# Deriving x on TensorE from the loaded transposed x, with a new load order and new engine orders, in a four-layer graph network

**Trace summary.** How to read it: one execution, slowest core, us unless ns; L and a number is a source line. 1 busy time by engine, 2 the same in 40 slices (tenths; PEclk the granted TensorE clock), 3 DMA queues, 4 the chain that set the end, 5 groups by cost and what they waited for, 6 DMA issues and landing times.

```text
span 131.8 us, 2219 instructions; the slowest of 8 cores (128.1 to 131.8 us)
## 1 busy us (share of the span) xinstructions
PE 109.8 (83%) x729; PEld 67.3 (51%) x729; DVE 95.5 (72%) x284; ACT 81.7 (62%) x179; POOL 70.8 (54%) x119
## 2 busy tenths in 40 slices
PE   0976999899869999999959679699999999999120
PEld 0916744665337544644635147578984548553000
DVE  4005957999999998898699928853392729986992
ACT  0059679980577987688485495577778655353802
POOL 6048974999167039833733418898769634400000
PEclk9999999999999999999999999999999999999955
DMA  2898999930000000000000000000000000000022
GB/s 53 195 290 262 339 321 362 304 152 2 0 2 0 0 5 0 0 0 0 0 5 2 0 0 0 0 5 0 0 5 0 0 0 0 2 5 0 4 78 80
DMA packets 4716, 8.15 MB, mean 62 GB/s; under 512 B 320, under 2 KB 2624, under 8 KB 4576
## 3 DMA queue, kind: packets, MB, share of 16 engines
q1 hardware_dynamic: 4704, 8.00, 19.8%
HBM read 7.48 MB, written 0.52 MB: 61 GB/s over the span
## 4 chain that ended last, share of the span: by engine, by line
PE 63%; DVE 14%; ACT 7%; DMA 5%; issue 4%; POOL 3%; SPq 1%; DVEq 0%; POOLq 0%; ACTq 0%
PE psum L1374 19%; PE psum L1369 6%; PE psum L1370 6%; PE psum L1364 5%; DMA const_sb<-in_consts_dram 5%; PE psum L1365 4%; PE psum L1413 3%; PE psum L1434 3%; DVE stats L1023 3%; PE psum L1360 2%; PE psum L1359 2%; PE psum L1358 2%; PE psum L1387 2%; ACT pair_hi L614 1%; PE psum L1764 1%
## 5 line engine op out<-in xcount | busy, mean ns | idle before, releaser
L383 POOL TENSOR_TENSOR w_lo<-w_raw,w_hi 128x544 f16<-128x544 f32 (+4 forms) x9 | 12.1, 1349 | 11.3 <-ACT w_raw L614 11.3
L383 POOL TENSOR_TENSOR a_lo<-a_in,a_hi 128x512 f16<-128x512 f32 x8 | 10.2, 1271 | 7.2 <-ACT a_hi L614 7.2
L1370 PE MATMUL psum<-h_hi,w_lo 128*128 128x256 f16 (+1 forms) x52 | 11.7, 272 | 0.0
L1369 PE MATMUL psum<-h_hi,w_hi 128*128 128x256 f16 (+1 forms) x52 | 11.7, 273 | 0.0
L614 ACT ACTIVATE pair_hi<-psum 128x256 f16<-128x256 f32 (+1 forms) x15 | 6.8, 477 | 7.0 <-PE psum L1374 5.8
L1364 PE MATMUL psum<-at_hi,pair_hi 128*128 128x512 f16 x24 | 9.1, 380 | 0.7 <-ACT pair_hi L742 0.5
L1374 PE MATMUL psum<-at_hi,pair_lo 128*128 128x512 f16 x32 | 9.2, 379 | 0.0
L1212 DVE SCALAR_TENSOR_TENSOR a_in<-psum,at_in 128x512 f32<-128x512 f32 x8 | 5.4, 687 | 5.2 <-ACT psum L830 5.0
L1365 PE MATMUL psum<-at_lo,pair_hi 128*128 128x512 f16 x24 | 9.1, 379 | 0.0
L1091 DVE TENSOR_REDUCE row<-psum 128x128 f32<-128x896 f32 x8 | 8.7, 1084 | 0.2
L728 ACT ACTIVATE pair_hi<-row,shift,rstd 128x128 f16<-128x128 f32 x16 | 6.6, 482 | 3.0 <-DVE shift L1066 3.0
(11 more groups left out here) (249 smaller groups left out, 370.3 us busy)
## 6 DMA issues: line engine op xcount, KB each, us to landing
w_raw<-in_weights_dram SPq DMA_DIRECT2D x1, 2050.0 KB, 15.2
at_in<-in_adjT_dram SPq DMA_DIRECT2D x4, 512.0 KB, 10.2
a_in<-in_adj_dram SPq DMA_DIRECT2D x2, 512.0 KB, 11.6
bias_sb<-in_biases_dram SPq DMA_DIRECT2D x1, 578.0 KB, 11.7
row<-in_x_dram SPq DMA_DIRECT2D x2, 256.0 KB, 11.0
out_dram<-row SPq DMA_DIRECT2D x4, 128.0 KB, 1.9
w_raw<-in_weights_dram SPq DMA_DIRECT2D x1, 448.0 KB, 10.9
row<-in_xT_dram SPq DMA_DIRECT2D x1, 256.0 KB, 12.6
```

The source lines that it names most:

```text
L383: return nc.gpsimd.tensor_tensor(dst, src, hi, ALU.subtract)
L1369: nc.tensor.matmul(dst, weights[0], hi, start=start, stop=False)
L1370: nc.tensor.matmul(dst, weights[1], hi, start=False, stop=False)
```

**Old kernel.**

| what | us |
|---|---|
| time, median of 3 runs | 134.19 (133.79 to 134.37) |
| the profiled execution, its own time | 133.57 |
| its span on the slowest core | 131.8 (8 cores: 128.1 to 131.8) |
| PE busy | 109.8 (83%) |
| DVE busy | 95.5 (72%) |
| ACT busy | 81.7 (62%) |
| POOL busy | 70.8 (54%) |

**Task.**

```python
def _L0_gnn_ref(features, A1, A2, W, W_edges, b):        # A1 = A2 = adj, N = 512, F = OUT = 128
    A_fwd = [A1, A2, shifted]                            # shifted: the identity rolled by one row
    A_list = A_fwd + [jnp.swapaxes(a, 1, 2) for a in A_fwd] + [eye]
    A = jnp.stack(A_list, axis=0)
    HW = jnp.einsum('bnf,rfo->rbno', features, W[:, :F]) + jnp.einsum('rd,rdo->ro', W_edges, W[:, F:])[:, None, None, :]
    AHW = jnp.einsum('rbnm,rbmo->rbno', A, HW)
    return jnp.max(AHW, axis=0) + b

x = _layernorm(x + _L0_gnn_ref(x, adj, adj, ...))   # x: 16 x 512 x 128, adj: 16 x 512 x 512, f32
x = _layernorm(x + _L1_gnn_ref(x, adj, ...))        # two graph convolutions with leaky relu, and a skip one
x = _layernorm(x + _L2_gnn_ref(x, adj, ...))        # aggregation, then a 128-256-128 perceptron
x = _layernorm(x + _L3_gnn_ref(x, ones, ...))       # 17-tap convolution, exp(-distance) message passing, GRU
```

**Change tried.** x is no longer loaded. Both graphs load xT, and TensorE transposes it into a PSUM bank (`x_src`); ScalarE takes `hi` from there and also copies x to SBUF (`x_copy`), VectorE takes `lo` (`x_lo`, now for both graphs). The constants are loaded first, and the list of loads has a new order. The edge terms go to banks 0 and 1 of graph 0 instead of two banks of graph 1, so the transposes of `adjT` no longer wait for `rel_rows_done`, and the adjacency products do. The `lo` part of the relation weights goes from GpSimd (after a scaling pass on ScalarE) to one VectorE instruction. ScalarE's list has one more activation at its end, a Tanh of one column. The lists of all engines are reordered, in the later layers too; those parts are cut here.

```diff
-        graph[0].a_src, graph[0].xT_src = psum[:, 4:8], graph[0].bank[2]
-        graph[1].a_src, graph[1].xT_src = graph[1].a_in, graph[1].xT_in
+        graph[0].a_src, graph[0].x_src = psum[:, 4:8], graph[0].bank[2].rearrange("p (t c) -> p t c", t=T)
+        graph[1].a_src, graph[1].x_src = graph[1].a_in, graph[1].bank[3].rearrange("p (t c) -> p t c", t=T)
...
-                (edges_load, 0), (edges_load, 1), (at_load, 0, 0), (consts_load,), (at_load, 0, 1), (x_load, 0),
-                (w_rel_load,), (w_gcn_load,), (biases_load,), (a_load, 1, 0), (at_load, 1, 0), (x_load, 1),
-                (at_load, 1, 1), (xT_load, 1), (a_load, 1, 1), (w_back_load,), (result_store, 0, 0),
-                (result_store, 0, 1), (result_store, 1, 0), (result_store, 1, 1)])
+                (consts_load,), (edges_load, 0), (edges_load, 1), (xT_load, 0), (at_load, 0, 0), (at_load, 0, 1),
+                (a_load, 1, 0), (w_rel_load,), (biases_load,), (w_gcn_load,), (xT_load, 1), (a_load, 1, 1),
+                (at_load, 1, 0), (at_load, 1, 1), (w_back_load,), (result_store, 0, 0), (result_store, 0, 1),
+                (result_store, 1, 0), (result_store, 1, 1)])
...
             def x_hi(g):
-                act.wait_ge(x_loaded[g], 16)
-                hi_from(graph[g].x[0], graph[g].x_in, SX).then_inc(s["x_hi_done"], 1)
+                act.wait_ge(s["x_psum"], g + 1)
+                hi_from(graph[g].x[0], graph[g].x_src, SX).then_inc(s["x_hi_done"], 1)
+
+            def x_copy(g):
+                act.wait_ge(x_lo_done[g], 1)
+                hi_from(graph[g].x_in, graph[g].x_src, 1.0).then_inc(s["x_copied"], 1)
...
-            def w_rel_scaled():
-
-                act.wait_ge(s["w_rel_hi_done"], 1)
-                hi_from(w_raw[:, 0:NRELW], w_raw[:, 0:NRELW], SW).then_inc(s["w_rel_scaled"], 1)
...
-                (relation_rows,), (at_hi, 0, 0), (at_hi, 0, 1), (x_hi, 0), (a_hi, 0, 0), (xT_hi, 0), (w_rel_hi,),
-                (a_hi, 0, 1), (ax_hi, 0), (w_rel_scaled,), (sum_rows, 0), (a_hi, 1, 0), (bias_rows,), (atx_hi, 0),
...
+                (xT_hi, 0), (relation_rows,), (x_hi, 0), (at_hi, 0, 0), (at_hi, 0, 1), (a_hi, 0, 0), (a_hi, 0, 1),
+                (w_rel_hi,), (a_hi, 1, 0), (x_copy, 0), (bias_rows,), (sum_rows, 0), (ax_hi, 0), (atx_hi, 0),
...
+                (gru_reset, 1, 1), (gru_update, 1), (gru_cand, 1, 0), (gru_cand, 1, 1), (result_first, 0),
+                (result_rest, 0), (result_first, 1), (result_rest, 1), (tables,)])
...
+            def w_rel_lo():
+                dve.wait_ge(s["w_rel_hi_done"], 1)
+                lo_from(w_lo[:, 0:NRELW], w_raw[:, 0:NRELW], w_hi[:, 0:NRELW], SW).then_inc(s["w_rel_lo_done"], 1)
...
-                    nc.tensor.matmul(graph[1].bank[2 + r // 4][:, (r % 4) * C:(r % 4 + 1) * C], edge_f_sb[:, r],
+                    nc.tensor.matmul(graph[0].bank[r // 4][:, (r % 4) * C:(r % 4 + 1) * C], edge_f_sb[:, r],
...
             def transpose_at(half):
 
                 b = graph[0]
                 pe.wait_ge(at_loaded[0][half], 16)
                 pe.wait_ge(s["consts_loaded"], 16)
-                pe.wait_ge(s["rel_rows_done"], 1)
...
-                (edge_terms,), (warm_up, 1), (warm_up, 4), (transpose_at, 0), (transpose_at, 1), (warm_up, 2),
-                (transpose_x,), (adjacency_x, 0, 0), (adjacency_x, 0, 1), (warm_up, 3), (adjacency_x_lo, 0, 0),
...
+                (warm_up, 1), (warm_up, 4), (warm_up, 2), (edge_terms,), (transpose_x, 0), (warm_up, 2), (warm_up, 3),
+                (warm_up, 1), (warm_up, 2), (transpose_at, 0), (warm_up, 2), (transpose_at, 1), (adjacency_x, 0, 0),
+                (adjacency_x, 0, 1), (adjacencyT_x, 0, 0), (adjacency_x_lo, 0, 0), (adjacencyT_x, 0, 1),
```

More of the change, by code:

```diff
@@ L165, in adj_resnorm @@
         zeros = sb("zeros", [P, N], F16)
+        first_use = sb("first_use", [P, 1])
         psum = ctx.enter_context(nc.psum_tensor("psum", [P, 4 * GRAPHS, N], F32))
@@ L366, in _ @@
         def _(pool):
-            steps, x_scaled_at = [0], []
+            steps = [0]
             def step(ins):
@@ L458, in xT_lo_last @@
                 lo_part(last.xT[1], last.xT_in, last.xT[0]).then_inc(xT_lo_done[GRAPHS - 1], 1)
[L460 to L470, removed]
             def gin_diagonal():
@@ L508, in x_and_bias @@
             def x_and_bias(g):
[L509 to L511 removed]
+                pool.wait_ge(s["x_copied"], g + 1)
                 pool.wait_ge(s["biases_loaded"], 16)
@@ L598, in _ @@
             run([
[L599 to L606, removed]
+                (idents,), (constants,), (vectors,), (x_and_bias, 0), (gcn_fold,), (xT_lo_last,), (w_gcn_lo,),
+                (weights_lo, 0), (x_and_bias, 1), (weights_lo, 1), (last_biases,), (weights_lo, 2), (weights_lo, 3),
+                (gin_diagonal,), (weights_lo, 4), (hidden_lo_first, 0), (weights_lo, 5), (sums_of_taps, 0),
+                (weights_lo, 6), (features, 0), (hidden_lo_first, 1), (sums_of_taps, 1), (tap_sums_lo, 0),
+                (h1_sum, 0), (h1_lo, 0), (h1_sum_lo, 0), (tap_sums_lo, 1), (features, 1), (x3T_and_shift, 0),
+                (h1_sum, 1), (kernel_lo, 0, 0), (h1_lo, 1), (kernel_lo, 0, 1), (kernel_lo, 0, 2), (x3T_and_shift, 1),
+                (h1_sum_lo, 1), (kernel_lo, 0, 3), (kernel_lo, 1, 0), (kernel_lo, 1, 1), (kernel_lo, 1, 2),
+                (kernel_lo, 1, 3)])
         @block.scalar
@@ L621, in adjacency, with tables @@
                 return ins
+            def tables():
+                act.wait_ge(s["zeros_done"], 1)
+                nc.scalar.activation(first_use[:], zeros[:, 0:1], ACT.Tanh)
             def at_hi(g, half):
@@ L636, in x_hi @@
             def x_hi(g):
-                act.wait_ge(x_loaded[g], 16)
-                hi_from(graph[g].x[0], graph[g].x_in, SX).then_inc(s["x_hi_done"], 1)
-            def xT_hi(g):
[L641 to L645, removed]
+                act.wait_ge(s["x_psum"], g + 1)
[3 more added lines that the diff above has]
+                hi_from(graph[g].x_in, graph[g].x_src, 1.0).then_inc(s["x_copied"], 1)
+            def xT_hi(g):
+                act.wait_ge(xT_loaded[g], 16)
+                hi_from(graph[g].xT[0], graph[g].xT_in, SX).then_inc(s["xT_hi_done"], 1)
             def xT_scaled_last():
@@ L669, in relation_rows @@
                 act.wait_ge(s["consts_loaded"], 16)
-                first, second = graph[1].bank[2], graph[1].bank[3]
+                first, second = graph[0].bank[0], graph[0].bank[1]
                 for cols, src, mask in ((slice(0, 2 * C), first[:, 0:2 * C], MASK_ROW),
@@ L902, in _ @@
[L902 to L906, removed]
@@ L912, in _ @@
-                (gru_reset, 1, 0), (gru_reset, 1, 1), (gru_update, 1), (gru_cand, 1, 0), (gru_cand, 1, 1),
-                (result_first, 0), (result_rest, 0), (result_first, 1), (result_rest, 1)])
+                (xT_hi, 0), (relation_rows,), (x_hi, 0), (at_hi, 0, 0), (at_hi, 0, 1), (a_hi, 0, 0), (a_hi, 0, 1),
+                (w_rel_hi,), (a_hi, 1, 0), (x_copy, 0), (bias_rows,), (sum_rows, 0), (ax_hi, 0), (atx_hi, 0),
+                (xT_hi, 1), (x_hi, 1), (xT_scaled_last,), (a_hi, 1, 1), (at_hi, 1, 0), (x_copy, 1), (shift_rows_hi,),
@@ new lines, in _ @@
+                (at_hi, 1, 1), (atx_hi, 1), (sum_rows, 1), (ax_hi, 1), (w_gcn_hi,), (w_back_hi, 0),
+                (w_back_scaled, 0), (rank_gcn_tiles,), (x1_hi, 0), (w_back_hi, 1), (w_back_hi, 2), (w_back_scaled, 1),
+                (p1_hi, 0, 0), (p1_hi, 0, 1), (w_back_hi, 3), (g1_hi, 0, 0), (g1_hi, 0, 1), (g1, 0, 0), (g1, 0, 1),
+                (x1_hi, 1), (w_back_scaled, 2), (p2_hi, 0, 0), (p2_hi, 0, 1), (w_back_hi, 4), (p1_hi, 1, 0),
+                (p1_hi, 1, 1), (relu2, 0, 0), (relu2, 0, 1), (g1, 1, 0), (g1_hi, 1, 0), (g1, 1, 1), (g1_hi, 1, 1),
@@ new lines, in _ @@
+                (w_back_scaled, 3), (x2_hi, 0), (w_back_hi, 5), (w_back_scaled, 4), (p2_hi, 1, 0), (p2_hi, 1, 1),
+                (agg_hi, 0), (relu2, 1, 0), (relu2, 1, 1), (w_back_hi, 6), (hidden, 0, 0), (hidden_hi, 0, 0),
+                (hidden, 0, 1), (hidden_hi, 0, 1), (w_back_scaled, 5), (w_back_scaled, 6), (x2_hi, 1), (x3_first, 0),
+                (x3T_hi, 0), (tap_sums_hi, 0), (agg_hi, 1), (features, 0), (x3T_copy, 0), (hidden_hi, 1, 0),
+                (hidden, 1, 0), (hidden, 1, 1), (hidden_hi, 1, 1), (h1_hi, 0), (h1, 0), (left_rows, 0),
@@ new lines, in _ @@
+                (tap_sums_hi, 1), (distance_exp, 0, 0), (x3_first, 1), (distance_exp, 0, 1), (h1_sum_hi, 0),
+                (x3T_hi, 1), (distance_exp, 0, 2), (kernel_hi, 0, 0), (features, 1), (h1_hi, 1), (h1, 1),
+                (kernel_hi, 0, 1), (kernel_hi, 0, 2), (x3T_copy, 1), (msg_hi, 0), (left_rows, 1),
+                (distance_exp, 0, 3), (h1_sum_hi, 1), (msg, 0), (xc_hi, 0), (distance_exp, 1, 0),
+                (distance_exp, 1, 1), (kernel_hi, 0, 3), (kernel_hi, 1, 0), (nmp_hi, 0), (distance_exp, 1, 2),
@@ new lines, in _ @@
```

(100 more changed lines are left out.)

76 lines of the change are left out of this document (5 added, 71 removed).

**After the run.** Change in run time: +0.89%.

| what | before | after |
|---|---|---|
| median us | 133.79 (133.49 to 134.37) | 135.11 (134.52 to 135.38) |
| ratio after to before | | 1.0089, 95% interval 1.0063 to 1.0115 |
| profiled execution, its own time | 133.57 | 135.34 |
| its span on the slowest core | 131.8 | 133.6 |
| PE, DVE, ACT, POOL busy | 109.8, 95.5, 81.7, 70.8 | 111.1, 95.0, 82.3, 62.8 |

What follows compares the result with a forecast made beforehand. The prediction took a start-up chain to bound the first 25 us, then a full VectorE. From 134.2 us it took 4 off the relations' start and gave 1 back for added work: 131.2 us, range 128.7 to 133.8.

Steps and rivals of the forecast that it cites:

- late constants, a table load and the edge rows: First 25 us: a start-up chain, not an engine, bounds; constants land at 8.14 us, then table load and edge rows.
- the transposes of adjT to end 1.8 us earlier: TensorE at the start: waiting only for adjT, the transposes end at 12.8 instead of 14.6 us.
- 4 us off the start of the relations: Graph 0's relations, at 24.51 us before: earlier adjT transposes, x transposes moved away and less ScalarE work take off 4 us.
- the full stretch of VectorE: From the relations on, VectorE is busy 4.97 of 5 us, so an earlier start should carry through.
- The added VectorE work: VectorE gains w_rel_lo, about 1.1 us, and graph 1's x_lo, about 0.7; with ScalarE's copies, 1 us is counted.
- the later reorders: Engine lists in the later layers: taken as neutral, with a spread of 1.5 us.
- The sentence on the other side: Gain ends as a wait at 25 us, last layers' orders stall TensorE 1 to 2 us: about 135.7; slower 0.09.
- The Tanh at the end: End of ScalarE's list: taken as hidden behind the last store.

**Why the prediction was wrong.**

The main cause of the slower time is the new orders of the engines behind the first layer. With those orders put back and all else of the change kept, the kernel took 133.2 us, at a ratio of 0.998 to the kernel before. With them it stands at 1.009, 1.5 us higher. Put alone into the old kernel they made it 3.8 us slower (137.2 us). Two parts of them are sized. Moving one GpSimd item, the lo part of graph 1's tap sum, ahead of two kernel tiles and a shift took off 1.0 us, which is the length of the wait that it made on TensorE. The order of the second and third layers, measured under the old order of the last, costs 1.2 us. The two parts sum to more than 1.5 because the rest of the new last layer wins back 0.7 us.

Two steps failed. The forecast was a ratio of 0.978 and the measured one is 1.009, 4.2 us apart. The changed start makes 2.7 us of this: 3 us of gain were forecast for it, and with the old orders behind it it gave 0.3 us, not clear of zero. The later orders make the other 1.5 us: they were put at nothing.

Point by point:

- The prediction took the start to be bound by late constants, a table load and the edge rows. That was so in the kernel before; in the changed one the table load starts at 0.72 us and GpSimd has the constants by 2.82.
- It took the transposes of adjT to end 1.8 us earlier. They end 1.3 us later, at 15.89 us for 14.61. Edges loaded behind the constants came 2.4 us later, and eight warm-up products (of zeros, which nothing reads) of 0.43 us each now stand ahead of the transposes in TensorE's list, from 9.94 to 13.56 us, though ScalarE had been reading adjT since 10.81. The diff shows both; the sum had neither. The warm-up products gave a part back: behind them the 16 transposes took 1.9 us of TensorE for 3.65, at the higher clock level. No run took them out, so what they cost on balance is not shown.
- It took 4 us off the start of the relations. The size missed: 1.3 us on the slowest core. Of the 4 us, 2.2 were to come between the transposes and the relations, by moving the transposes of x away and by a shorter stretch on ScalarE. The stretch did become 2.6 us shorter (7.3 for 9.9), but that is luck in part. TensorE had no gap there before and never waited for ScalarE until 24.17 us, so ScalarE's passes bound nothing. What went out of TensorE's list was the transposes of x, 0.9 us, and ten warm-up products, 2.6 us, which the prediction did not name; the stretch is now bound by ScalarE for a part.
- It expected an earlier start to carry through the full stretch of VectorE, less 1 us. Between cores of one execution it does carry: in the kernel before, four cores started the relations 3.4 us ahead of the others and ended 3.1 us ahead. Between the kernels less arrived. With the old orders behind the changed start, a lead of 1.98 us at the first relation was 0.66 us at the last maximum, 1.3 us at the end of the second layer, 1.1 us in the profiled span, 0.6 us over all cores and 0.3 us in the measured time. The direction was right, the size was not. The added VectorE work was sized right (1.08 us for the split of the relation weights, 0.68 for that of x); where the rest of the lead went is not shown.
- The step that gave the wrong side was "the later reorders I take as neutral with a spread of 1.5 us". They cost 1.5 us with the new start and 3.8 us without it. The sentence on the other side did name stalls of 1 to 2 us on TensorE from the new orders, and that half of it came true with too small a chance. Its other half, a gain that ends as a wait at 25 us, did not: the changed kernel's lead was still 1.55 us at the end of the second layer.
- The Tanh at the end cost nothing that the tail shows: from TensorE's last product to the end of the span it is 10.2 us for 10.1.

Putting one item of the second and third layers' order back is a warning about such sizes. When VectorE again finished graph 1's x2 first, the kernel took 139.4 us, where 132.9 was expected. The four instructions of x2 met GpSimd's splits and took 3.9 us for 1.1, TensorE's gaps grew, and its granted clock fell to 0.55. With GpSimd held off during them it was 136.7 us. That the waits of 1.7 and 1.4 us seen in the changed kernel make up the 1.2 us is argued from the traces and not shown.

**What to carry to other kernels.**

A change that reorders the lists of all engines is two changes. Run the start with the old orders and the old start with the new orders before crediting either, and count what is put ahead of a stage in its own engine's list, warm-up work too, beside what the stage waits for. A half put back from another list can bring stalls that neither whole list has, as it did here in two kernels (waits of 2.9 and 3.1 us), so read its trace before its time. An item of a slow engine that one wait of TensorE hangs on is worth that wait whole when TensorE has no gap behind it: here one moved item was worth 1.0 us. Look at all cores before crediting a lead at the start: it was 1.3 us between the slowest cores of the two kernels, and 3.4 us between cores of one.

**What the runs showed of the hardware.**

VectorE's f32 tensor_scalar from SBUF to SBUF (128x128) took 0.34 us alone and up to 1.31 us beside GpSimd's tensor_tensor of 1.2 to 1.7 us, and 0.34 us again when GpSimd was held off; the kernel took 2.8 us less by the ratios. The Trainium skill, in "SBUF — State Buffer", section "SBUF: two separate sides", says that VectorE and GpSimd take a shared port pair as an exclusive lock, and that whichever starts first has it for the whole instruction. This trace agrees: four small instructions went at the pace of three large ones.

TensorE's granted clock held at 1.00 in the changed kernel, with 5.64 us busy of 10 and then 3.74 of 5. Where VectorE finished graph 1's x2 first, it fell to 0.55 in 75 to 80 us (5.29 of 10, then 1.45 of 5), and stayed at 0.50, the 1.2 GHz level, for the next 5 us, though the engine was busy throughout. A stall can thus cost more than its own length: moving one GpSimd item ahead of the tap sums took away a wait of 3.1 us and a clock of 0.70 and 0.62 in the 10 us around it, and the kernel took 3.6 us less. The Trainium skill, in "TensorE: Matmul & The Clock Gate", section "Part 1: The HAM clock gate", has the gate follow how busy the engine was lately, with two levels; the rows agree.

The two edge loads of 56 KB landed later with 82.5 KB of constants issued ahead of them. The slower of the two took 3.1 to 4.1 us from issue to landing on the eight cores, where with the edges issued first it took 2.1 to 2.2. The loads behind them changed too, so that the constants alone do this is not shown.
